# A state-space scan on one Trainium2 core: GpSimd's products written over the states, and one drive moved ahead of each

## The chip, the core and the metric

The kernel runs on one core of one Trainium2 chip. A core has TensorE (matmuls, which write to PSUM alone), VectorE, ScalarE, GpSimd and SyncE, which issues the DMAs here. Each engine works through its own instructions in order, and engines wait for one another by semaphores. The metric is the device time of one execution in microseconds (us); less is better. The median of three runs of the kernel before is 11921.99 us.

## The reference

The model is a convolution block with a selective scan (a state-space layer), and after it an attention and a feed-forward layer. What the change touches is the scan:

```python
def _selective_scan(u, delta, A, Bs, Cs, D):
    ...
    def step(hst, inp):
        u_i, dt_i, b_i, c_i = inp
        dA = jnp.exp(dt_i[..., None] * A)
        hst = dA * hst + (dt_i * u_i)[..., None] * b_i[:, :, None, :]
        y = jnp.einsum('bkdn,bkn->bkd', hst, c_i)
        return (hst, y)
    h0 = jnp.zeros((bb, k, d, n), u.dtype)
    _, ys = lax.scan(step, h0, (u_t, dt_t, b_t, c_t))
    return ys.transpose(1, 2, 3, 0) + D[None, :, :, None] * u
```

There are 8 images (b), 4 directions (k), 192 channels (d), 16 states (n) and 4096 positions. For each channel and state the decay exp(dt·A) multiplies the state and the drive dt·u·B is added; the state times C, summed over the 16 states, is the output y.

## The kernel before

The program has three phases: `phase_inputs`, `phase_scan` and `phase_outputs`. The change lies in `phase_scan`.

**Chunks and tiles.** A sequence (one image, one direction) is cut into NC = 4 chunks of T = 1024 positions. The 32 sequences make 128 chunks, done one after the other; a loop turn of the program holds 16 of them. A chunk's 192 × 16 rows make NS = 24 tiles of 128 × 1024, in eight triples. In the text **s9** is VectorE's scan of tile 9 (`scan`, L1019: state = decay × state before + drive), **w** is a product of states and C on VectorE (`weigh`, L1028) and **W** one on GpSimd (`weigh`, L1068); **D** is a drive that GpSimd makes (`drive`, L1059). A prime (s3′, D0′) means the next chunk's.

**Who makes what.** ScalarE makes each decay (`expo`, L851), two tiles ahead of the scan. Six triples are driven by GpSimd: 18 drives a chunk, in a ring of four places, so that drive p waits for the scan of the drive four before it. The triples 3 and 4 (tiles 9 to 14) are "turned": ScalarE scales a transposed copy (`scale_du`, L892), and TensorE transposes it back into PSUM (`turn_back`, L759). VectorE scans all 24 tiles. Of a driven triple it weighs the first two tiles itself, and GpSimd the third; the turned tiles are all GpSimd's. So GpSimd has 18 drives and 12 products a chunk. TensorE then sums the three products of a triple over the states (`reduce_states`, L779), "reduce(0)" to "reduce(7)".

**Places.** Tiles that VectorE weighs have their state in PSUM (`pd`). Those that GpSimd weighs are "kept" in SBUF: five places (`HOME`), two in `h` and three in `shared`. All products go to `hC`, six places by i % 6, so a product of triple j waits for reduce(j − 2).

**State over chunks.** At step i ScalarE first saves the last column of tile i (`save_state`, L859: carry), for the next chunk of the sequence; in a sequence's last chunk nothing is saved. Then it makes decay i + 2, and then what the tables STEPS, SCALE and SCALE_NEXT put there for the chunk to come. Step 22 also holds the copy of the chunk after next's projection out of PSUM (`copy_x_dbl`, L868), and step 23 begins with carry 23.

**TensorE's order.** In a chunk: reduce(0), `add_up` (L735 to L740, sixteen matmuls for the next chunk's step size), reduce(1), turn_back 9 and 10, reduce(2), turn_back 11 to 14, reduce(3) to reduce(6), and then `make_x_dbl` (L709, what `copy_x_dbl` reads), `turn_b`, `make_step`, reduce(7).

The wait that ties reduce(j) to GpSimd is

```python
pe.wait_ge(S.hc_pool, done(weighed_pool(n, 3 * j + 2)))
```

## Time and profile before

| | us |
|---|---|
| median of three runs | 11921.99 |
| lowest and highest run | 11921.44 and 11932.99 |
| the profiled execution | 11914.97 |
| its span, first to last instruction | 11913.1 |
| VectorE busy in it | 10609.2 (89%) |
| GpSimd busy | 9202.2 (77%) |
| TensorE busy (matmul) | 9362.5 (79%) |
| ScalarE busy | 8588.0 (72%) |

The profiled execution takes 11914.97 us, of which 1.9 us lie outside the span. The scan phase begins with VectorE's first scan at 840.46 us and lies in the stretch from 840 to 10350 us. The rest are the phases before and after it, which the change leaves alone. In a timeline row the columns are start, duration, engine, line, operation, output and inputs, and in brackets the idle time of the engine before it with what ended it; a row with "x3" merges three instructions. "L" numbers are lines of the kernel before.

### The profile page before, as it was taken

The page shows a single profiled execution, that of the slowest core. Times are in us where ns is not written, and L with a number is a line of the kernel's source. Part 1 is how long each engine was busy: PE and PEld are TensorE (multiplying, and loading weights), DVE is VectorE, ACT ScalarE, POOL GpSimd, SP SyncE. Part 2 cuts the span into 40 slices and gives each one's busy share as a digit, 9 for nine tenths or more (in the row PEclk, how much of TensorE's full clock was granted, in tenths as well). Part 3 has the DMA queues.
Part 4 walks back from the last instruction along what each step waited for, and adds up shares of the span by engine and source line. Part 5 has one row for each costly group of instructions (what it writes and reads, how often), then busy time and mean ns, then how long its engine had stood idle before and what let it go on. Part 6 is the DMA issues. An engine that isn't in the chain of part 4 may idle for free. (4 is left out here: it accounts for less than half of the span.)

```text
span 11913.1 us, 144039 instructions
## 1 busy us (share of the span) xinstructions
PE 9362.5 (79%) x34584; PEld 3295.2 (28%) x34584; DVE 10609.2 (89%) x6847; ACT 8588.0 (72%) x13829; POOL 9202.2 (77%) x3956
## 2 busy tenths in 40 slices
PE   8877777777777777777777777777777777598888
PEld 2322222222222222222222222222222222133333
DVE  6769999999999999999999999999999999866565
ACT  6767777777777777777777777777777777555555
POOL 0019999999999999999999999999999999611210
PEclk9988888888888888888888888888888888799998
DMA  3347777777777777777777777777777777643441
GB/s 106 116 132 181 179 183 172 180 182 182 173 178 183 179 173 182 181 181 173 183 182 181 173 178 183 178 174 183 179 183 173 186 187 190 156 104 94 106 106 48
DMA packets 577591, 1948.35 MB, mean 164 GB/s; under 512 B 106614, under 2 KB 111638, under 8 KB 562198
## 3 DMA queue, kind: packets, MB, share of 16 engines
q1 hardware_dynamic: 573714, 1938.65, 68.0%
q8 instruction: 265, 4.34, 0.2%
q14 instruction: 536, 4.39, 0.1%
q10 hardware_dynamic: 3076, 0.97, 0.1%
HBM read 1532.38 MB, written 406.85 MB: 163 GB/s over the span
## 5 line engine op out<-in xcount | busy, mean ns | idle before, releaser
L1059 POOL TENSOR_TENSOR dBu<-rep,shared 128x1024 f32<-128x1024 f32 x2304 | 5372.9, 2359 | 992.7 <-DMA rep<-dd_dram 867.6
L779 PE MATMUL py<-hC,fold 128*32 128x512 f32 x12288 | 2600.2, 767 | 1046.5 <-ACT y L926 617.8
L851 ACT ACTIVATE pd<-rep,a_now 128x1024 f32<-128x1024 f32 x2304 | 2561.1, 1112 | 454.9 <-DVE hC L1028 204.5
L1019 DVE TENSOR_TENSOR_SCAN pd<-pd,carry,dBu 128x1024 f32<-128x1024 f32 x1152 | 2698.4, 2342 | 8.2 <-ACT pd L851 7.1
L1068 POOL TENSOR_TENSOR hC<-shared 128x1024 f32<-128x1024 f32 x1024 | 2405.4, 2362 | 208.4 <-DVE shared L1019 196.0
L1028 DVE TENSOR_TENSOR hC<-pd,shared 128x1024 f32<-128x1024 f32 x1536 | 1881.3, 1225 | 341.3 <-PE py L779 178.2
L892 ACT ACTIVATE shared<-shared,turned_b 128x192 f32<-128x192 f32 x4096 | 1552.5, 442 | 15.5 <-ACT shared L879 5.4
L1068 POOL TENSOR_TENSOR hC<-h,shared 128x1024 f32<-128x1024 f32 x512 | 1200.5, 2355 | 208.3 <-DVE h L1019 200.8
L779 PEld LDWEIGHTS py<-hC,fold 128*32 128x32 f32 x12288 | 487.5, 129 | 2865.8 <-issue 2133.5
L759 PE MATMUL pd<-eye,shared 128*128 128x128 f32 x6144 | 856.9, 287 | 387.5 <-DVE h L1019 270.9
L1019 DVE TENSOR_TENSOR_SCAN shared<-pd,carry,dBu 128x1024 f32<-128x1024 f32 x384 | 899.3, 2342 | 0.0
L1019 DVE TENSOR_TENSOR_SCAN pd<-pd,dBu 128x1024 f32<-128x1024 f32 x384 | 876.3, 2282 | 20.1 <-ACT pd L851 18.9
L759 PEld LDWEIGHTS pd<-eye,shared 128*128 128x128 f32 x6144 | 693.8, 145 | 702.1 <-DVE h L1019 324.4
L1019 DVE TENSOR_TENSOR_SCAN shared<-shared,carry,pd 128x1024 f32<-128x1024 f32 x384 | 876.9, 2325 | 7.2 <-issue 1.7
L1738 POOL TENSOR_TENSOR shared<-shared 96x1024 f32<-96x1024 f32 x56 | 139.0, 2512 | 933.8 <-DMA shared<-y_dram 933.8
L727 PE MATMUL pp<-xdbl,w_dt 38*96 38x512 f32 x1024 | 752.5, 873 | 100.9 <-ACT turned_b L872 100.0
L735 PE MATMUL pp<-W,neg 97*96 97x512 f32 x1024 | 617.7, 688 | 15.6 <-ACT W L911 8.7
L851 ACT ACTIVATE shared<-rep,a_now 128x1024 f32<-128x1024 f32 x512 | 583.7, 1140 | 10.9 <-POOL hC L1068 2.7
L859 ACT ACTIVATE carry<-pd 128x1 f32<-128x1 f32 x1152 | 189.2, 164 | 534.7 <-DVE hC L1028 517.4
L740 PE MATMUL pp<-LG,eye 96*96 96x512 f32 x1024 | 491.6, 602 | 93.2 <-ACT LG L916 93.2
L767 PE MATMUL py<-u,w_skip 96*96 96x512 f32 x1024 | 563.7, 677 | 0.0
L736 PE MATMUL pp<-E,eye 96*96 96x512 f32 x1024 | 533.1, 601 | 0.0
(176 smaller groups left out, 13544.0 us busy)
## 6 DMA issues: line engine op xcount, KB each, us to landing
rep<-dd_dram SPq DMA_DIRECT2D x1024, 768.0 KB, 12.1
shared<-bc_dram SPq DMA_DIRECT2D x3584, 128.0 KB, 5.1
u<-u_dram SPq DMA_DIRECT2D x128, 768.0 KB, 5.7
dd_dram<-LG SPq DMA_DIRECT2D x256, 384.0 KB, 3.9
dd_dram<-RL SPq DMA_DIRECT2D x256, 384.0 KB, 4.3
y_dram<-y SPq DMA_DIRECT2D x256, 384.0 KB, 6.6
shared<-y_dram SPq DMA_DIRECT2D x63, 1536.0 KB, 16.0
u_dram<-shared SPq DMA_DIRECT2D x32, 1536.0 KB, 7.5
```

Of the source, the lines that this page charges most:

```text
L727: last = mm(pp[0:HALF, t2(t)], w_dt[:, half * HALF:(half + 1) * HALF], xdbl[:, t2(t)], start=True, stop=True)
L735: mm(pp[0:HALF, t2(t)], neg[:, :], W1[:, t2(t)], start=True, stop=False)
L736: mm(pp[0:HALF, t2(t)], eye, E[:, t2(t)], start=False, stop=False)
L759: last = nc.tensor.transpose(pd[:, i % 2, block_of(q)], turned_dbu[:, q, half * 3 + g, :, :], eye128[:, :])
L767: last = mm(py[0:HALF, t2(t)], w_skip[:, half, :], u[:, s, half, t2(t)], start=False, stop=False, skip_group_check=True)
L779: last = mm(py[32 * g:32 * g + 32, t2(t)], fold[:, :], hC[:, j % 2 * 3 + g, t2(t)], start=(j % 4 == 0), stop=(j % 4 == 3), skip_group_chec ...
L851: go(dst, rep[:, half, 0, g, :], ACT.Exp, scale=a_now[:, column(i)]).then_inc(S.exped, 1)
L892: go(turned_dbu[:, q, :, j, :], turned_du[:, q, :, :], ACT.Identity, scale=turned_b[:, s, q, j:j + 1]).then_inc(S.scaled, 1)
L1019: v.tensor_tensor_scan(turned(state(i), k), turned(decay, k), turned(drive, k), first, ALU.mult, ALU.add).then_inc(S.scanned, 1)
L1028: v.tensor_tensor(hC[:, i % 6, :], pd[:, i % 2, :], CC[:, r, :], ALU.mult).then_inc(S.hc_dve, 1)
L1059: nc.gpsimd.tensor_tensor(dBu[:, ring(c, p), :], rep[:, half, 1, g, :], BB[:, r, :], ALU.mult).then_inc(S.dbu, 1)
L1068: nc.gpsimd.tensor_tensor(hC[:, i % 6, :], kept(i), CC[:, r, :], ALU.mult).then_inc(S.hc_pool, 1)
```

## The change

1. GpSimd's products are written over the kept state itself, and TensorE sums them from there. There are six kept places in place of five (KEPT.index(i) % 6). A kept place is free again when the triple of the tile six kept tiles earlier has been reduced; `expo` of a turned tile and `scan` of a kept driven tile wait for that.
2. `hC` holds VectorE's twelve products a chunk alone, so its six places last three driven triples: a w waits for the reduce of the triple that was driven three triples before.
3. Since the product destroys the state, GpSimd waits for the carry of the tile before it weighs it (in chunks whose state is saved).
4. On GpSimd the third tile's product stands behind the first drive of the next triple: D6 before W2, D9 before W5, D15 before W17, D0′ before W20. W8 stays ahead of W9, W23 stays last in the chunk.
5. TensorE: turn_back 11 goes ahead of reduce(2), the second `skip` ahead of reduce(5).
6. ScalarE's tables: relu at step 2, copy_du at step 10, other counts of scalings.

```diff
-        h_own = sb("h", [128, 2, T])
+        h_own = sb("h", [128, 3, T])
...
         def kept(i):
 
-            slot = HOME[KEPT.index(i)]
-            return h_own[:, slot, :] if slot < 2 else h_shared[:, slot - 2, :]
+            slot = KEPT.index(i) % 6
+            return h_own[:, slot, :] if slot < 3 else h_shared[:, slot - 3, :]
+
+        def weighted(i):
+
+            return kept(i) if is_kept(i) else hC[:, place(i) // 3 % 3 * 2 + i % 3, :]
 
         def state(i):
 
             return kept(i) if is_kept(i) else pd[:, i % 2, :]
...
+        def kept_reduced(n, i):
+
+            before = KEPT.index(i) - 6
+            return (n + before // 12) * 8 + KEPT[before % 12] // 3 + 1
+
+        def weighted_reduced(n, i):
+
+            before = place(i) - 9
+            return (n + before // DRIVEN) * 8 + tile_at(before % DRIVEN) // 3 + 1
...
 
-        LEAD, AHEAD = 2, 12
+        LEAD, AHEAD = 2, 13
...
                 pe.wait_ge(S.hc_pool, done(weighed_pool(n, 3 * j + 2)))
                 for t in range(2):
                     for g in range(3):
-                        last = mm(py[32 * g:32 * g + 32, t2(t)], fold[:, :], hC[:, j % 2 * 3 + g, t2(t)],
+                        last = mm(py[32 * g:32 * g + 32, t2(t)], fold[:, :], weighted(3 * j + g)[:, t2(t)],
                                   start=(j % 4 == 0), stop=(j % 4 == 3), skip_group_check=True)
                 last.then_inc(S.reduced, 1)
...
                 reduce_states(n, 1)
                 turn_back(bk, c, 9)
                 turn_back(bk, c, 10)
+                turn_back(bk, c, 11)
                 reduce_states(n, 2)
-                turn_back(bk, c, 11)
                 turn_back(bk, c, 12)
...
                 reduce_states(n, 4)
                 if left:
                     add_up(n + 1, 1)
+                skip(n, s, 1)
                 reduce_states(n, 5)
-                skip(n, s, 1)
                 if left:
                     turn_du(n + 1, 1)
                 reduce_states(n, 6)
...
                 if is_turned(i):
-                    act.wait_ge(S.hc_pool, done(weighed_pool(*kept_before(n, i))))
-                    for count in kept_carried(bk, c, i):
-                        act.wait_ge(S.carried, done(count))
+                    act.wait_ge(S.reduced, done(kept_reduced(n, i)))
                     dst = kept(i)
...
             STEPS = {0: [(absolute, 0)],
-                     1: [(exp_abs, 0), (relu, 0)],
-                     2: [(one_plus, 0)],
+                     1: [(exp_abs, 0)],
+                     2: [(relu, 0), (one_plus, 0)],
                      5: [(log, 0)],
                      8: [(copy_delta, 0)],
-                     11: [(copy_du, 0)],
+                     10: [(copy_du, 0)],
                      13: [(absolute, 1), (exp_abs, 1)],
                      14: [(relu, 1), (one_plus, 1)],
                      17: [(log, 1)],
                      18: [(copy_delta, 1)],
                      20: [(copy_du, 1)]}
-            SCALE = {0: 3, 1: 1, 3: 3, 4: 2, 5: 7, 6: 3, 7: 1}
-            SCALE_NEXT = {20: 3, 21: 3, 22: 1, 23: 5}
+            SCALE = {0: 2, 2: 2, 3: 2, 4: 2, 5: 6, 6: 5}
+            SCALE_NEXT = {20: 4, 21: 3, 23: 6}
...
                     if is_kept(i):
-                        dve.wait_ge(S.hc_pool, done(weighed_pool(*kept_before(n, i))))
-                        for count in kept_carried(bk, c, i):
-                            dve.wait_ge(S.carried, done(count))
+                        dve.wait_ge(S.reduced, done(kept_reduced(n, i)))
...
                 dve.wait_ge(S.scanned, done(scanned(n, i)))
                 if i < 12:
                     dve.wait_ge(c_loaded[r], done((n + 1) * 64))
-                dve.wait_ge(S.reduced, done(n * 8 + i // 3 - 1))
-                v.tensor_tensor(hC[:, i % 6, :], pd[:, i % 2, :], CC[:, r, :], ALU.mult).then_inc(S.hc_dve, 1)
+                dve.wait_ge(S.reduced, done(weighted_reduced(n, i)))
+                v.tensor_tensor(weighted(i), pd[:, i % 2, :], CC[:, r, :], ALU.mult).then_inc(S.hc_dve, 1)
...
-            def weigh(n, i):
+            def weigh(bk, c, i):
                 half, r, g = where(i)
+                n = bk * NC + c
                 pool.wait_ge(S.scanned, done(scanned(n, i)))
                 if i < 12:
                     pool.wait_ge(c_loaded[r], done((n + 1) * 64))
-                pool.wait_ge(S.reduced, done(n * 8 + i // 3 - 1))
-                nc.gpsimd.tensor_tensor(hC[:, i % 6, :], kept(i), CC[:, r, :], ALU.mult).then_inc(S.hc_pool, 1)
+                if c < NC - 1:
+                    pool.wait_ge(S.carried, done(carries(bk, c, i)))
+                nc.gpsimd.tensor_tensor(kept(i), kept(i), CC[:, r, :], ALU.mult).then_inc(S.hc_pool, 1)
...
@@ -1074,14 +1069,20 @@
                 n = bk * NC + c
                 for j in range(8):
                     if is_turned(3 * j):
+                        if j == 3:
+                            weigh(bk, c, 8)
                         for i in range(3 * j, 3 * j + 3):
-                            weigh(n, i)
+                            weigh(bk, c, i)
                     else:
                         p = place(3 * j) + 3
                         if left or p < DRIVEN:
-                            for g in range(3):
-                                drive(n, c, p + g)
-                        weigh(n, 3 * j + 2)
+                            drive(n, c, p)
+                        if j not in (0, 5):
+                            weigh(bk, c, 3 * j - 1)
+                        if left or p < DRIVEN:
+                            drive(n, c, p + 1)
+                            drive(n, c, p + 2)
+                weigh(bk, c, NS - 1)
             chunk_loop(pool, body)
```

GpSimd at the end of a chunk, before: W20, then D0′, D1′, D2′ and W23.

```order
L1068 TENSOR_TENSOR hC<-shared 128x1024 [waits reduced]
L1054 ISA
L1059 TENSOR_TENSOR dBu<-rep,shared 128x1024 [waits scanned,b_loaded0,rep_loaded0]
L1058 REGISTER_ALU
L1059 TENSOR_TENSOR dBu<-rep,shared 128x1024 [waits scanned]
L1058 REGISTER_ALU
L1059 TENSOR_TENSOR dBu<-rep,shared 128x1024 [waits scanned]
L1064 REGISTER_ALU
L1067 REGISTER_ALU [waits scanned]
L1068 TENSOR_TENSOR hC<-shared 128x1024 [waits reduced]
```

Now: D0′, W20, D1′, D2′, W23.

```order
L1051 REGISTER_ALU [waits b_loaded0,rep_loaded0]
L1052 TENSOR_TENSOR dBu<-rep,shared 128x1024 [waits scanned]
L1062 REGISTER_ALU [waits scanned]
L1063 TENSOR_TENSOR shared<-shared 128x1024 [waits carried]
L1051 REGISTER_ALU
L1052 TENSOR_TENSOR dBu<-rep,shared 128x1024 [waits scanned]
L1051 REGISTER_ALU
L1052 TENSOR_TENSOR dBu<-rep,shared 128x1024 [waits scanned]
L1058 REGISTER_ALU
L1062 REGISTER_ALU [waits scanned]
L1063 TENSOR_TENSOR shared<-shared 128x1024 [waits carried]
```

W20 has moved behind D0′, and both products wait for `carried` where they waited for `reduced`.

GpSimd at the start of the next chunk, before: D3′, D4′, D5′ and W2′.

```order
L1059 TENSOR_TENSOR dBu<-rep,shared 128x1024 [waits scanned,b_loaded1]
L1058 ISA
L1059 TENSOR_TENSOR dBu<-rep,shared 128x1024 [waits scanned]
L1058 REGISTER_ALU
L1059 TENSOR_TENSOR dBu<-rep,shared 128x1024 [waits scanned]
L1064 REGISTER_ALU
L1067 ISA [waits c_loaded0,scanned]
L1068 TENSOR_TENSOR hC<-h,shared 128x1024 [waits reduced]
```

Now:

```order
L1052 TENSOR_TENSOR dBu<-rep,shared 128x1024 [waits scanned,b_loaded1]
L1051 ISA
L1052 TENSOR_TENSOR dBu<-rep,shared 128x1024 [waits scanned]
L1051 REGISTER_ALU
L1052 TENSOR_TENSOR dBu<-rep,shared 128x1024 [waits scanned]
L1051 REGISTER_ALU [waits b_loaded2]
L1052 TENSOR_TENSOR dBu<-rep,shared 128x1024 [waits scanned]
L1062 ISA [waits c_loaded0,scanned]
L1063 TENSOR_TENSOR h<-h,shared 128x1024 [waits carried]
```

D6′ (the drive that waits for `b_loaded2`) has come ahead of W2′.

ScalarE at steps 22 and 23, before: the decay of tile 0′, the copy of the projection, one scaling, carry 23, the decay of tile 1′.

```order
L851 ACTIVATE pd<-rep,a_now 128x1024 [waits hc_dve,rep_loaded0]
L864 REGISTER_ALU
L865 ISA [waits pe_x]
L866 ISA [waits bc_stored]
L868 ACTIVATE xdbl<-pp 38x1024 [waits b_turned,pe_dt]
L891 ISA
L892 ACTIVATE shared<-shared,turned_b 128x6x32 [waits scaled]
L856 REGISTER_ALU
L859 ACTIVATE carry<-shared 128x1 [waits scanned]
L851 ACTIVATE pd<-rep,a_now 128x1024 [waits scanned]
```

Now:

```order
L846 ACTIVATE pd<-rep,a_now 128x1024 [waits hc_dve,rep_loaded0]
L859 REGISTER_ALU
L860 ISA [waits pe_x]
L861 ISA [waits bc_stored]
L863 ACTIVATE xdbl<-pp 38x1024 [waits b_turned,pe_dt]
L851 REGISTER_ALU
L854 ACTIVATE carry<-shared 128x1 [waits scanned]
L846 ACTIVATE pd<-rep,a_now 128x1024 [waits scanned]
```

Carry 23, the carry before the last decay row, still stands behind the copy of the projection (`xdbl<-pp`); the scaling between them is gone.

## Rows read from the trace of the kernel before

**Rows 1.** Windows: the scan stretch alone, busy us (and count) by engine.

```profile
core 0: us, PE busy (x) PEld busy (x) DVE busy (x) ACT busy (x) POOL busy (x), PEclk, DMA share, GB/s
840.00:10350.00 9510.00, 7356.40 (x28600) 2565.23 (x28598) 9062.97 (x4862) 7183.79 (x11791) 8928.73 (x3839) 0.86 0.76 179
```

**Rows 2.** Page, part 5: products on VectorE and GpSimd.

```profile
L1068 POOL TENSOR_TENSOR hC<-shared 128x1024 f32<-128x1024 f32 x1024 | 2405.4, 2362 | 208.4 <-DVE shared L1019 196.0
L1028 DVE TENSOR_TENSOR hC<-pd,shared 128x1024 f32<-128x1024 f32 x1536 | 1881.3, 1225 | 341.3 <-PE py L779 178.2
...
L1738 POOL TENSOR_TENSOR shared<-shared 96x1024 f32<-96x1024 f32 x56 | 139.0, 2512 | 933.8 <-DMA shared<-y_dram 933.8
```

**Rows 3.** Waits: us in total, times, longest us.

```profile
DVE hC L1028 <- PE py L779: 178.2, 70, 5.2
...
ACT xdbl L868 <- PE pp L709: 56.7, 70, 11.1
```

**Rows 4.** Timeline of VectorE, 4181 to 4223 us: start, us, engine, line, [idle before].

```profile
4181.41 2.28 DVE L1019 TENSOR_TENSOR_SCAN shared<-pd,dBu 128x1024 f32<-128x1024 f32 x1
...
4191.73 2.28 DVE L1019 TENSOR_TENSOR_SCAN shared<-pd,dBu 128x1024 f32<-128x1024 f32 x1
...
4201.16 2.34 DVE L1019 TENSOR_TENSOR_SCAN h<-pd,carry,dBu 128x1024 f32<-128x1024 f32 x1
4203.78 2.36 DVE L1019 TENSOR_TENSOR_SCAN pd<-pd,carry,dBu 128x1024 f32<-128x1024 f32 x1 [0.29 <-ACT pd L851]
...
4220.31 2.34 DVE L1019 TENSOR_TENSOR_SCAN shared<-pd,carry,dBu 128x1024 f32<-128x1024 f32 x1
4222.75 4.58 DVE L1019 TENSOR_TENSOR_SCAN shared<-shared,carry,pd 128x1024 f32<-128x1024 f32 x2
```

**Rows 5.** Timeline of GpSimd, 4184 to 4257 us.

```profile
4184.20 2.34 POOL L1068 TENSOR_TENSOR hC<-shared 128x1024 f32<-128x1024 f32 x1
4186.51 6.98 POOL L1059 TENSOR_TENSOR dBu<-rep,shared 128x1024 f32<-128x1024 f32 x3
4194.17 2.35 POOL L1068 TENSOR_TENSOR hC<-shared 128x1024 f32<-128x1024 f32 x1 [0.68 <-DVE shared L1019]
4196.48 6.99 POOL L1059 TENSOR_TENSOR dBu<-rep,shared 128x1024 f32<-128x1024 f32 x3
4203.66 2.35 POOL L1068 TENSOR_TENSOR hC<-h,shared 128x1024 f32<-128x1024 f32 x1 [0.18 <-PE py L779]
...
4235.41 4.70 POOL L1068 TENSOR_TENSOR hC<-shared 128x1024 f32<-128x1024 f32 x2
...
4256.62 2.35 POOL L1068 TENSOR_TENSOR hC<-shared 128x1024 f32<-128x1024 f32 x1 [0.29 <-issue]
```

**Rows 6.** Timeline of TensorE, 4186 to 4222 us.

```profile
4186.60 3.43 PE L779 MATMUL py<-hC,fold 128*32 128x512 f32 x12 [0.80 <-POOL hC L1068]
4189.96 3.62 PE L709 MATMUL pp<-u,w_x 96*38 96x512 f32 x8
...
4208.17 3.64 PE L779 MATMUL py<-hC,fold 128*32 128x512 f32 x12 [4.55 <-ACT y L926]
...
4219.68 1.92 PE L779 MATMUL py<-hC,fold 128*32 128x512 f32 x12
4221.53 2.27 PE L759 MATMUL pd<-eye,shared 128*128 128x128 f32 x16
```

**Rows 7.** Timeline of ScalarE, 4193 to 4239 us.

```profile
4193.85 1.02 ACT L868 ACTIVATE xdbl<-pp 38x1024 f32<-38x1024 f32 x1 [0.53 <-PE pp L709]
...
4195.11 0.19 ACT L859 ACTIVATE carry<-shared 128x1 f32<-128x1 f32 x1
...
4201.24 1.13 ACT L892 ACTIVATE shared<-shared,turned_b 128x192 f32<-128x192 f32 x3
...
4202.46 1.12 ACT L851 ACTIVATE pd<-rep,a_now 128x1024 f32<-128x1024 f32 x1
...
4238.45 0.19 ACT L859 ACTIVATE carry<-shared 128x1 f32<-128x1 f32 x1
```

More of the change, by code:

```diff
@@ L440, in phase_scan @@
         KEPT = tuple(i for i in range(NS) if TRIPLES[i // 3][1] == 3 or i % 3 == 2)
-        HOME = (0, 1, 2, 3, 4, 0, 1, 2, 3, 4, 2, 3)
         def is_kept(i):
```

12 lines of the change are left out of this document (removed).

## The prediction, made before the changed kernel was run

> **What bounds the kernel now.** I read the scan stretch first, by itself [rows 1]: of 9510 us VectorE is busy 9062.97 and GpSimd 8928.73, at a mean granted TensorE clock of 0.86. So 95% and 94%: VectorE sets the pace, and GpSimd, which makes its drives and takes a third of its tiles, is almost as full. Per chunk (128 of them) VectorE has 70.8 us of work in 74.3 us, so that 3.5 us a chunk are all that any change of waits can win. Next the products [rows 2]: those on VectorE have 341.3 us of idle time before them, 178.2 of it behind TensorE's reduce, in 70 waits of at most 5.2 us [rows 3]. They are w15 in the main, which needs a place in `hC` that reduce(3) has to free. That is the one large wait that the change can take away.
>
> Then one chunk's end in the four timelines, to see what follows on what. VectorE ends s20 at 4181.41 + 2.28 = 4183.69 [rows 4]. GpSimd begins W20 at 4184.20 [rows 5]; reduce(6) starts at 4186.60, as W20 ends, and takes 3.43 us; make_x_dbl is next on TensorE and ends at 4189.96 + 3.62 = 4193.58 [rows 6]. ScalarE, which has waited 0.53 us for it (such waits come 70 times, [rows 3]), copies it until 4194.87, and saves carry 23 at 4195.11 [rows 7]. GpSimd's W23 does not care: it starts at 4194.17, 0.16 us after s23 ends (4191.73 + 2.28) [rows 4, 5]. W2′ follows at 4203.66 [rows 5], and reduce(0) at 4208.17, having waited for ScalarE's copy of y [rows 6]. From there TensorE is without a gap through add_up and reduce(1) (4219.68) to turn_back 9 (first half of the row at 4221.53, so done at 4222.66), and s9 starts at 4222.75 [rows 4, 6]. s8 ended 0.1 us before that, at 4220.31 + 2.34 = 4222.65 [rows 4]. So **reduce(0) to s9 is 14.58 us without slack**, and every us by which reduce(0) comes later is a us on VectorE.
>
> **The change part by part.**
>
> *Places.* w15 will wait for reduce(0), and s17 for reduce(3), since tile 9 held its place. s17 stands behind w15, s16 and w16, 1.225 + 2.34 + 1.225 = 4.8 us later [rows 2, 4], and the longest wait was 5.2 [rows 3]; at most 0.4 us of a wait could come back, 70 × 0.4 = 28. copy_du, a step earlier, lets make_step and so reduce(3) come sooner. I take the whole **178.2 us as won**; the bound below is 150.
>
> *W20 behind D0′.* D0′ waits for s20, as W20 did, so it takes W20's place: 4184.20 to 4186.51, and W20 starts at 4186.51, **2.31 us later** [rows 5]. Reduce(6), make_x_dbl and the copy shift with it: the copy ends at 4194.87 + 2.31 = 4197.18. What covered that before was 0.5 us of nothing on ScalarE; it was waiting already.
>
> *W23 behind the carry.* Carry 23 is behind that copy on ScalarE. With its 0.19 us it is made at about 4197.4, and W23 starts then instead of at 4194.17: **3.2 us later**. Behind W23 on GpSimd stand D3′ to D6′ and W2′: one drive more than before. At 6.98 / 3 = 2.33 us each [rows 5], W2′ starts 5 × 2.33 = 11.6 us after W23, at 4209.0, and ends at 4211.3. D6′ itself waits for s2′ (ended 4203.50, [rows 4]), long done at 4206.7. reduce(0) therefore starts at 4211.4 where it started at 4208.17 [rows 6], and s9 moves by the same 3.2 us. Drives D3′ to D5′ are later by 3.2 us too, but the first of them is due at s3′ (4203.78) and would be ready at 4197.4 + 4.66 = 4202.1: hidden.
>
> *ScalarE late at steps 23 to 1.* The decay of tile 3′ ended at 4202.46 + 1.12 = 4203.58 and s3′ started 0.2 us later, after 0.29 of waiting [rows 4, 7]. It shifts by 2.31 less one scaling that step 0 no longer has (1.13 / 3 = 0.38, [rows 7]): 1.9 us. That stall lies ahead of s9 in the same chunk, so it is inside the 3.2 us, not added. Where W23 waits for no carry (the last chunk of a sequence), it is the 1.9 us that remain.
>
> *W14 behind carry 14.* W14 is the second product of the row at 4235.41, so it started at 4237.76 [rows 5]; carry 14 is ready at 4238.45 + 0.19 = 4238.64 [rows 7]. That is 0.9 us of new wait on GpSimd, and behind it products and drives follow closely up to W20, with 0.29 us of idle time ahead of it [rows 5]. So D0′, and with it the whole chain, is another **0.6 us** late. With W9 to W13 the carry comes right behind the scan, and costs nothing that GpSimd doesn't make up at W14.
>
> *Products in place.* They cost 2362 ns now [rows 2]. The nearest GpSimd rows written over an input are the sums at L1738: 2512 ns, on 96 partitions, behind a DMA [rows 2]. I take no difference; the upper end is 0.15 us for each of the two products on the chain (W23, W2), 96 × 0.3 = 29 us.
>
> *TensorE's reordering and ScalarE's tables* beyond what stands above: turn_back 11 ahead of reduce(2), skip ahead of reduce(5). skip now fills a stretch in which reduce(5) waits for W17, itself 2.31 us later. Nothing that VectorE waits for hangs on either: 0.
>
> *The clock.* reduce(6) took 3.43 us and reduce(0) 3.64, the same twelve matmuls as reduce(1) in 1.92 [rows 6]: the low level of 1.2 GHz after idle time, the high one of 2.4 behind a long run. In the changed order TensorE stands idle 2.3 us longer ahead of reduce(6). The Trainium skill ("TensorE: Matmul & The Clock Gate", Part 1) says that the half clock is the default and activity releases it, so that a longer idle time makes it likelier that reduce(6) runs wholly at the low level. By that rule reduce(6) costs 0.2 us more, as reduce(0) shows, and the sum would be 96 × 0.2 = 20 us higher. I leave it in the range.
>
> **The sum.** 96 chunks follow one whose state is saved: 96 × (3.2 + 0.6) = 365. 32 − 1 = 31 follow a sequence's last chunk, 7 of them at a turn of the loop, where I count nothing: 24 × 1.9 = 46. Cost 411, gain 178: **+233 us**. The profiled execution is 11914.97, so 12148; it lies 7 us below the runs' median, so 12155 on the median's scale.
>
> **The rivals.**
>
> *A, faster: only the wait goes.* If TensorE ran reduce(6) and make_x_dbl at its high level, they would need 1.92 + 1.8 in place of 3.43 + 3.62 us [rows 6], 3.3 us less, and carry 23 would be there before s23 ends. Then s9 is not late, and 178.2 us are won: 11922 − 178 = 11744. Deciding is whether the copy ends before 4194. Against it: make_x_dbl is at 3.62 us though it comes right behind reduce(6). For it: the gap is on the busiest engine. The Trainium skill ("Perfetto Trace Analysis", Optimization Strategy) says to find the gaps of that engine and what blocks it; by that alone this case is the answer.
>
> *B, almost the same: reduce(0) does not carry the delay.* reduce(0) had 4.55 us of idle time before it [rows 6]. If add_up got through faster, or was not in VectorE's way, the ScalarE delay alone would count: 127 × 1.9 − 178 = +63, 11985. Against it: the 14.58 us from reduce(0) to s9 are unbroken.
>
> *C, slower still: GpSimd's lateness feeds itself.* W20 waits for D0′, W23 for W20 over TensorE and ScalarE, and the next W20 for W23. That round is 28 products and drives at 2.33 and 8.6 us from W20's end (4188.8) to W23's start (4197.4): 73.8 us. It decides once it is longer than the chunk itself, which comes to about 76 by my sum; so not in the typical chunk. But where make_step is slow, carry 14 comes later, and with 1.4 us instead of 0.6 in every chunk, and the two small upper ends, the sum is 77 + 20 + 29 higher: 12281.
>
> **Chances and range.** Forecast 0.55, C 0.17, B 0.16 (half of it within the bound for no change, as the gain may be larger or a part of the 1.9 us hidden), A 0.12. A measurement of this kernel can tell about 0.2%, 24 us, from no change. Faster 0.12, same 0.08, slower 0.80. Eight times in ten the time lies between B's and C's: 11970 to 12300.
>
> **What would show it.** Right: w's wait for TensorE (178.2) is gone; a new wait of GpSimd's product for ScalarE's carry, some 3 us for W23 in three of four chunks; ScalarE's copy of the projection waits about 2.5 us in nearly every chunk, where it was 0.5; s9 waits for turn_back 9 (TensorE) in most chunks, and s3 or s1 for a decay; reduce(0) starts on GpSimd's product and no longer on y; VectorE's busy time in the scan is unchanged. Wrong: W23 starting within 0.5 us of s23's end, or s9 without a wait. If both hold the time is A's. If W23 is late and s9 is not, it is B's.

## The result, and the profile after

The changed kernel takes **12330.42 us** (median of four runs, 12325.5 to 12342.22), the kernel before beside it 11927.49: ratio 1.0342, 95% interval 1.0329 to 1.0355. That is **+403 us** where +233 were forecast, slower as forecast, and 30 us above the upper end of the range.

VectorE's groups come first (columns: shapes and count, busy us, mean ns, and the idle time ahead with what ended it). Line numbers are the changed kernel's: scan L1012, w L1021, W L1063, drive L1052, decay L846, carry L854, copy of the projection L863, copy of y L921, turn_back L756, reduce L776.

```profile
L1012 DVE TENSOR_TENSOR_SCAN pd<-pd,carry,dBu 128x1024 f32<-128x1024 f32 x1152 | 2700.6, 2344 | 207.9 <-ACT pd L846 206.5
L1021 DVE TENSOR_TENSOR hC<-pd,shared 128x1024 f32<-128x1024 f32 x1536 | 1880.7, 1224 | 175.2 <-DMA shared<-bc_dram 44.4 <-DVE pd L1012 26.0 <-issue 6.4
...
L1012 DVE TENSOR_TENSOR_SCAN shared<-shared,carry,pd 128x1024 f32<-128x1024 f32 x288 | 664.0, 2333 | 219.1 <-PE pd L756 189.3 <-ACT shared L846 17.8 <-issue 11.9
...
L1012 DVE TENSOR_TENSOR_SCAN shared<-pd,dBu 128x1024 f32<-128x1024 f32 x96 | 219.1, 2282 | 106.7 <-ACT pd L846 106.7
```

The w group answers to [rows 2]: its 178.2 us behind TensorE's reduce are gone, as the change meant, and 341.3 us of idle time are 175.2. Three other groups wait now: scans of tiles in `pd` for a decay, the scan of tile 9 for turn_back (TensorE), and, in the form without a carry, which only the first chunk of a sequence has, a scan into `shared` for a decay. The list of waits shows who is behind that (us in total, times, longest):

```profile
POOL shared L1063 <- ACT carry L854: 586.5, 265, 5.4
...
ACT xdbl L863 <- PE pp L706: 482.2, 128, 12.0
...
DVE pd L1012 <- ACT pd L846: 260.6, 243, 3.7
...
DVE shared L1012 <- PE pd L756: 195.4, 92, 2.9
...
DVE shared L1012 <- ACT pd L846: 109.7, 29, 4.0
```

ScalarE's copy waits 482.2 us for make_x_dbl where it waited 56.7 [rows 3], in all 128 chunks; GpSimd's products in `shared` wait 586.5 for a carry (those in `h` 110.7 more), which they didn't wait for at all.

One passage from chunk to chunk, GpSimd first (s20 ended at 4941.40, s23 at 4951.72):

```profile
4943.84 2.37 POOL L1063 TENSOR_TENSOR shared<-shared 128x1024 f32<-128x1024 f32 x1
4946.16 4.68 POOL L1052 TENSOR_TENSOR dBu<-rep,shared 128x1024 f32<-128x1024 f32 x2
4955.84 2.35 POOL L1063 TENSOR_TENSOR shared<-shared 128x1024 f32<-128x1024 f32 x1 [5.01 <-ACT carry L854]
4958.15 9.29 POOL L1052 TENSOR_TENSOR dBu<-rep,shared 128x1024 f32<-128x1024 f32 x4
4967.40 2.36 POOL L1063 TENSOR_TENSOR h<-h,shared 128x1024 f32<-128x1024 f32 x1
```

W20 starts 2.44 us behind s20, W23 4.12 us behind s23 (0.16 in [rows 4] and [rows 5]), then four drives and W2′, which ends at 4969.76. TensorE, between W20 and the copy, and at reduce(0):

```profile
4946.26 1.07 PE L776 MATMUL py<-hC,fold 128*32 128x512 f32 x2 [2.75 <-POOL shared L1063]
...
4949.82 4.58 PE L706 MATMUL pp<-u,w_x 96*38 96x512 f32 x8
...
4969.81 1.07 PE L776 MATMUL py<-hC,fold 128*32 128x512 f32 x2 [7.42 <-POOL h L1063]
```

ScalarE in the same passage, behind two rows of the steps 14 and 15 before it, which are read further down:

```profile
4925.53 1.02 ACT L921 ACTIVATE y<-py 96x1024 f32<-96x1024 f32 x1 [3.29 <-PE py L776]
...
4928.59 1.12 ACT L846 ACTIVATE pd<-rep,a_now 128x1024 f32<-128x1024 f32 x1
...
4954.65 1.02 ACT L863 ACTIVATE xdbl<-pp 38x1024 f32<-38x1024 f32 x1 [3.62 <-PE pp L706]
4955.57 0.19 ACT L854 ACTIVATE carry<-shared 128x1 f32<-128x1 f32 x1
```

And VectorE: s17, then s1′ and s9′ of the next chunk.

```profile
4929.91 2.29 DVE L1012 TENSOR_TENSOR_SCAN shared<-pd,dBu 128x1024 f32<-128x1024 f32 x1 [3.99 <-ACT pd L846]
...
4956.98 2.36 DVE L1012 TENSOR_TENSOR_SCAN pd<-pd,carry,dBu 128x1024 f32<-128x1024 f32 x1 [1.57 <-ACT pd L846]
...
4984.61 4.58 DVE L1012 TENSOR_TENSOR_SCAN shared<-shared,carry,pd 128x1024 f32<-128x1024 f32 x2 [2.44 <-PE pd L756]
```

W20 (4943.84), reduce(6) (4946.26), make_x_dbl (4949.82 to 4954.40), the copy (4954.65), carry 23 (4955.57), W23 (4955.84), W2′ (to 4969.76), reduce(0) (4969.81), s9 (4984.61): that is the forecast's chain, link by link.

**VectorE's lost time by tile.** For every run I took from VectorE's records the start of each instruction less the end of the one before it (plus the 0.085 us by which neighbours overlap), added up over the 128 chunks. "d1" is the second product of delta and u, behind s20. Waits that are alike in every kernel (w6 has 71 to 77 us in each) are not listed. All in us:

| kernel | time | s1 | s2 | s3 | s9 | s11 | w15 | s16 | s17 | other |
|---|---|---|---|---|---|---|---|---|---|---|
| before | 11927 | 2 | 36 | 18 | 21 | 28 | 196 | 0 | 1 | |
| after | 12330 | 192 | 52 | 68 | 234 | 1 | 26 | 22 | 112 | |
| e1 copy behind carry 23 | 12150 | 0 | 226 | 71 | 13 | 1 | 26 | 34 | 150 | |
| e2 W20 first | 12039 | 15 | 38 | 37 | 269 | 1 | 26 | 7 | 23 | |
| e3 W2 first | 12292 | 171 | 48 | 66 | 38 | 1 | 26 | 66 | 260 | |
| e4 old sequence | 11923 | 11 | 34 | 18 | 4 | 1 | 26 | 20 | 130 | s12, s13 51 |
| e5 y at 16 | 12314 | 20 | 39 | 22 | 121 | 1 | 26 | 72 | 0 | d1 361 |
| e6 e4 + y at 16 | 12163 | 12 | 40 | 18 | 2 | 1 | 26 | 2 | 0 | d1 409 |
| e7 before + new sequence | 12240 | 142 | 52 | 113 | 28 | 102 | 173 | 0 | 0 | |
| e8 before + carry waits | 12370 | 28 | 33 | 35 | 22 | 413 | 192 | 0 | 1 | |
| e9 e4 + y at 15 | 11765 | 4 | 36 | 11 | 3 | 1 | 26 | 21 | 0 | s12, s13 25 |
| e10 e8 + turn_back 11 | 11860 | 11 | 37 | 70 | 28 | 1 | 52 | 0 | 0 | s12 41 |
| e11 e4, transposes twice | 11919 | 4 | 39 | 14 | 3 | 18 | 26 | 0 | 22 | s12, s13 171 |
| e12 after, transposes twice | 12411 | 217 | 56 | 66 | 251 | 3 | 26 | 0 | 21 | s12, s13 134 |
| e13 after + y at 15 | 12245 | 228 | 46 | 75 | 192 | 1 | 26 | 46 | 0 | |
| e14 before + y at 15 | 12493 | 341 | 56 | 167 | 26 | 18 | 234 | 0 | 0 | |
| e15 before + TensorE's order + y at 15 | 11991 | 10 | 39 | 61 | 21 | 1 | 219 | 0 | 0 | |

From before to after the columns change by +469 (s1, s2, s3, s9), −27 (s11), −170 (w15) and +134 (s16, s17): +406 of the +411 by which the profiled spans differ (11913.1 to 12323.7). So the table holds nearly the whole loss, and each experiment is read by its columns.

### The profile page after: what moved, and what is told of

It is laid out like the page before. It is cut to its first block and busy times, and to the rows that moved or that the text cites. A ratio compares the mean times of both kernels' runs of the same rounds, so it can differ in the third digit from the quotient of the medians.

```text
span 12323.7 us, 142978 instructions
## 1 busy us (share of the span) xinstructions
PE 9286.7 (75%) x34584; PEld 3271.5 (27%) x34584; DVE 10631.1 (86%) x6847; ACT 8558.6 (69%) x13829; POOL 9189.5 (75%) x3956
## 5 line engine op out<-in xcount | busy, mean ns | idle before, releaser
L1052 POOL TENSOR_TENSOR dBu<-rep,shared 128x1024 f32<-128x1024 f32 x2304 | 5375.4, 2360 | 1027.8 <-DMA rep<-dd_dram 889.2
L776 PE MATMUL py<-hC,fold 128*32 128x512 f32 x6144 | 2123.1, 829 | 1323.8 <-POOL h L1063 896.4
L1012 DVE TENSOR_TENSOR_SCAN pd<-pd,carry,dBu 128x1024 f32<-128x1024 f32 x1152 | 2700.6, 2344 | 207.9 <-ACT pd L846 206.5
L846 ACT ACTIVATE pd<-rep,a_now 128x1024 f32<-128x1024 f32 x2304 | 2560.8, 1112 | 393.2 <-DVE hC L1021 173.5
L1063 POOL TENSOR_TENSOR shared<-shared 128x1024 f32<-128x1024 f32 x768 | 1808.2, 2362 | 689.0 <-ACT carry L854 586.5
L1021 DVE TENSOR_TENSOR hC<-pd,shared 128x1024 f32<-128x1024 f32 x1536 | 1880.7, 1224 | 175.2 <-DMA shared<-bc_dram 44.4
L1063 POOL TENSOR_TENSOR h<-h,shared 128x1024 f32<-128x1024 f32 x768 | 1802.7, 2356 | 113.8 <-ACT carry L854 110.7
L776 PE MATMUL py<-shared,fold 128*32 128x512 f32 x3072 | 1424.4, 775 | 0.0
L776 PE MATMUL py<-h,fold 128*32 128x512 f32 x3072 | 1212.3, 682 | 176.5 <-POOL h L1063 100.6
L756 PE MATMUL pd<-eye,shared 128*128 128x128 f32 x6144 | 830.0, 282 | 473.2 <-DVE shared L1012 317.5
L776 PEld LDWEIGHTS py<-hC,fold 128*32 128x32 f32 x6144 | 364.0, 134 | 2694.9 <-issue 1317.5
L1012 DVE TENSOR_TENSOR_SCAN pd<-pd,dBu 128x1024 f32<-128x1024 f32 x384 | 877.4, 2285 | 59.6 <-ACT pd L846 54.2
L756 PEld LDWEIGHTS pd<-eye,shared 128*128 128x128 f32 x6144 | 669.4, 142 | 783.9 <-DVE shared L1012 477.3
L1012 DVE TENSOR_TENSOR_SCAN shared<-shared,carry,pd 128x1024 f32<-128x1024 f32 x288 | 664.0, 2333 | 219.1 <-PE pd L756 189.3
L1012 DVE TENSOR_TENSOR_SCAN shared<-pd,carry,dBu 128x1024 f32<-128x1024 f32 x288 | 674.4, 2342 | 3.0 <-ACT pd L846 3.0
L1012 DVE TENSOR_TENSOR_SCAN h<-pd,carry,dBu 128x1024 f32<-128x1024 f32 x288 | 674.4, 2342 | 0.0
L1012 DVE TENSOR_TENSOR_SCAN h<-h,carry,pd 128x1024 f32<-128x1024 f32 x288 | 652.4, 2318 | 0.3 <-issue 0.2
L706 PE MATMUL pp<-u,w_x 96*38 96x512 f32 x1024 | 539.5, 675 | 37.1 <-DMA u<-u_dram 36.1
```

Of the source, the lines that this page charges most:

```text
L706: last = mm(pp[0:XD, t2(t)], w_x[:, half, :], u[:, s, half, t2(t)], start=(half == 0), stop=(half == 1))
L756: last = nc.tensor.transpose(pd[:, i % 2, block_of(q)], turned_dbu[:, q, half * 3 + g, :, :], eye128[:, :])
L776: last = mm(py[32 * g:32 * g + 32, t2(t)], fold[:, :], weighted(3 * j + g)[:, t2(t)], start=(j % 4 == 0), stop=(j % 4 == 3), skip_group_ch ...
L846: go(dst, rep[:, half, 0, g, :], ACT.Exp, scale=a_now[:, column(i)]).then_inc(S.exped, 1)
L1012: v.tensor_tensor_scan(turned(state(i), k), turned(decay, k), turned(drive, k), first, ALU.mult, ALU.add).then_inc(S.scanned, 1)
L1021: v.tensor_tensor(weighted(i), pd[:, i % 2, :], CC[:, r, :], ALU.mult).then_inc(S.hc_dve, 1)
```

## The experiments

**e1, the copy behind the carry**

```diff
-                        if left >= 2 and i == 22:
+                        if left >= 2 and i == 23:
                             copy_x_dbl(n + 2)
```

> Only ScalarE's order is changed, at one place: the copy of the projection (x_dbl) goes from step 22 to step 23, behind carry 23 and the decay of tile 1'. Theory 1 (chain over the carry: W20 late, reduce(6) and make_x_dbl late, the copy late, carry 23 behind it, so W23, W2', reduce(0) and s9 late): W23 starts within 0.5 us of s23's end, where it waited 3.6 us at the median of the three chunks of four that keep their state; s9's wait for turn_back 9 (195 us) falls below 80. The copy itself stays as late as it was, since TensorE sets it, so the wait for a decay at s1 (192 us) moves to s2 and s3 in part. In sum s20 to s9 moves by some 1.9 us in every chunk in place of 4.15, 3.58 and 5.69 in three of four: gain 32 x (2.3 + 1.7 + 3.8) = 250 us, to 12080 us (12000 to 12150). Theory 2 (GpSimd itself is late, by the products behind the drives and in place, and the carry is only the last of what it waits for): W23's wait changes its name and W23 does not come earlier; 12290 to 12340.

12149.98 us, ratio 1.0195 (1.0166 to 1.0224). Theory 1: W23 starts 0.31 us behind s23, s9's wait falls from 234 to 13. The copy is as late as before, and the wait for a decay goes from s1 to s2 (226), more of it than I had counted; so 180 us came, at the edge of the range.

**e2, W20 ahead of the drive**

```diff
+                        if j == 7:
+                            weigh(bk, c, 20)
                         if left or p < DRIVEN:
                             drive(n, c, p)
-                        if j not in (0, 5):
+                        if j not in (0, 5, 7):
                             weigh(bk, c, 3 * j - 1)
```

> Only GpSimd's product of tile 20 goes back ahead of the next chunk's first drive; the waits for the carry and the other five places stay as in the change. Theory 1 (chain from W20): reduce(6) comes 2.3 us earlier, so the copy's wait for make_x_dbl falls from 3.8 us to about 1.5 and W23's wait for its carry from 3.6 us to 1.3. Each of the 120 passages from chunk to chunk gains up to 2.3 us: -240, to 12090 us (12050 to 12150). Theory 2 (the wait for the carry as such is the cost, whatever is ahead of it): W23's wait stays above 3 us, 12290 or more. A rival on the other side: the first drive, 2.3 us later, is missed by s0', and VectorE gets a new wait at s0 of up to 120 x 1 us.

12038.63 us, ratio 1.0093 (1.0069 to 1.0118), 11 us under the range: 292 us of the 403 by one product moved back by one drive. s1 to s3 are almost as before. s9 still waits (269): W2′ stands behind its drive, and W23 starts 2.4 to 2.9 us late. s17's wait went as well (23), which I had not expected.

**e3, W2 ahead of the drive**

```diff
+                        if j == 1:
+                            weigh(bk, c, 2)
                         if left or p < DRIVEN:
                             drive(n, c, p)
-                        if j not in (0, 5):
+                        if j not in (0, 1, 5):
                             weigh(bk, c, 3 * j - 1)
```

> Only GpSimd's product of tile 2 goes back ahead of the drive that the change put before it (so W23 is followed by three drives and W2', not by four). Theory 1: reduce(0) follows W2' at once, so it starts 2.33 us earlier, and so does turn_back 9: s9's 195 us of waiting for it go down to 20 to 60, while W23's wait for its carry and the copy's wait for make_x_dbl stay as they are (some 3.6 and 3.8 us), and so does the wait for decays at s1. About -170 us: 12160 us (12110 to 12220). Theory 2 (ScalarE's late decays at s1 to s3 set the pace, s9's wait lies beside them): the 195 us turn up as a wait elsewhere before s20, 12280 to 12340.

12291.52 us, ratio 1.0299 (1.0271 to 1.0327), a miss: 39 us for 170. That is theory 2's figure, though s1 to s3, which it named as the reason, wait about as before (285 us for 312). s9 stopped waiting as theory 1 expected (38). But VectorE's groups show a new wait at the scans into `shared`:

```profile
L1012 DVE TENSOR_TENSOR_SCAN shared<-pd,carry,dBu 128x1024 f32<-128x1024 f32 x288 | 675.0, 2344 | 225.6 <-ACT carry L854 166.6 <-ACT pd L846 58.9
...
L1012 DVE TENSOR_TENSOR_SCAN shared<-shared,carry,pd 128x1024 f32<-128x1024 f32 x288 | 663.5, 2332 | 22.6 <-PE pd L756 13.1 <-issue 6.4 <-ACT shared L846 0.8
```

s17 rose from 112 to 260: it now waits in 68 of the 96 chunks that follow a saved state, where s9 had waited before. What comes free at s9 is lost at s17. That made s17 a question of its own.

**e4, GpSimd's sequence of the kernel before**

```diff
+                        if j not in (0, 5):
+                            weigh(bk, c, 3 * j - 1)
                         if left or p < DRIVEN:
                             drive(n, c, p)
-                        if j not in (0, 5):
-                            weigh(bk, c, 3 * j - 1)
```

> GpSimd's sequence of drives and products is that of the kernel before; the products stay in place, the waits for the carries and the orders of TensorE and ScalarE stay as in the change. Theory 1 (the order starts the chain, the carry passes it on): without the order the copy's wait falls to about 0.5 to 1.5 us, W23's wait to about 1 us, s9's wait below 60 us, and nearly all of the loss goes: 11960 us (11900 to 12040). Theory 2 (the in-place product or the wait for the carry costs by itself): 12100 to 12330.

11923.42 us, ratio 0.9993 (0.9981 to 1.0005). Without the new sequence on GpSimd the whole loss is gone; in-place products and waits for the carry, with TensorE's and ScalarE's new orders, come out even. But even is not the 178 us that the places were to bring: s17 waits 130 us here.

**e5 and e6, the copy of y at step 16, in the changed kernel and in e4**

```diff
-                    if i == 14:
+                    if i == 16:
                         copy_y(n, 0)
```

> The changed kernel with ScalarE's copy of the first half of y at step 16 in place of 14, nothing else. In one chunk of four s17 waits 3.5 us for ScalarE (112 us in all): reduce(3) is 5 us later there, and the copy, which waits for it, holds up the decays behind it. Theory 3 (ScalarE's queue behind that copy): s17's wait falls below 30 us, and the time by about 100: 12230 us (12190 to 12270). Rival (the place: s17 writes where tile 9's weighted states stood, which reduce(3) reads): s17 waits for TensorE by name in place of ScalarE, as long as now; 12300 to 12340. On the other side: reduce(4), which needs the copied y's place, comes up to 5 us later and with it add_up and delta's step, so that W or s20 wait: up to 12400.

> GpSimd's sequence of the kernel before (as in e4) and the copy of y at step 16 (as in e5). In e4 s17 still waits 130 us in all. Theory 3: that goes, 11923 - 110 = 11813 us (11780 to 11860), about 1% under the kernel before. Rival (the place): 11900 to 11940.

12313.8 us, ratio 1.0333 (1.0309 to 1.0358), and 12163.2 us, 1.0201 (1.0178 to 1.0224). In both s17's wait is gone: it is ScalarE's queue behind the copy, not the place. Both times are misses all the same, by what I had named for e5 as the other side. e6 pays 409 us at d1. e5 pays 361 there, and gains only 17 us although s1 to s3 and s9 fall from 546 to 202. reduce(4) and add_up wait for the copy of y, delta for add_up, and VectorE for delta (e6's group):

```profile
L995 DVE TENSOR_TENSOR RL<-pp,u 96x1024 f32<-96x1024 f32 x256 | 309.3, 1208 | 451.3 <-ACT LG L916 451.3
```

**e7 and e8, the two parts alone in the kernel before**

```diff
                     if is_turned(3 * j):
+                        if j == 3:
+                            weigh(n, 8)
                         for i in range(3 * j, 3 * j + 3):
...
-                            for g in range(3):
-                                drive(n, c, p + g)
-                        weigh(n, 3 * j + 2)
+                            drive(n, c, p)
+                        if j not in (0, 5):
+                            weigh(n, 3 * j - 1)
+                        if left or p < DRIVEN:
+                            drive(n, c, p + 1)
+                            drive(n, c, p + 2)
+                weigh(n, NS - 1)
```

> The kernel before with GpSimd's new sequence alone: products in their own places, no wait for a carry, TensorE and ScalarE as before. Theory 1: W20 and with it the copy of the projection are 2.3 us late, W23 is not (it waits for no carry). W2' ends behind one drive more, at about the time at which reduce(0) started anyway. So s20 to s9 grows by ScalarE's lateness at s1 to s3 alone, 1.9 us in 120 passages: +230, 12155 us (12090 to 12200), s9 waiting little (below 80 us). Theory 4 (the sequence does nothing without the carry): 11930 to 11980.

12240.36 us, ratio 1.026 (1.023 to 1.0291). s1 and s3 take 235 us more, near the forecast for ScalarE's lateness; s9 doesn't wait. What I had missed is s11, 74 more, and with it the time is 40 us above the range.

```diff
-            def weigh(n, i):
+            def weigh(bk, c, i):
...
                 pool.wait_ge(S.reduced, done(n * 8 + i // 3 - 1))
+                if c < NC - 1:
+                    pool.wait_ge(S.carried, done(carries(bk, c, i)))
...
```

> The kernel before with GpSimd's waits for the carries alone (each product of the first three chunks of four also waits for its tile's carry; its place, the sequence and all else as before). Theory 1 (the wait costs only where the chain before it is late): W23 starts 0.9 us later, hidden by reduce(0)'s wait for y; W14 0.6 us later, carried to W20: 96 x 0.6 = 58, so 11985 us (11930 to 12030). Rival (the wait as such is the cost): 12100 or more.

12370.22 us, ratio 1.0366 (1.0336 to 1.0396): the rival's figure, and at first sight it says that the wait itself is the cost. The group that waits says where:

```profile
L1019 DVE TENSOR_TENSOR_SCAN h<-h,carry,pd 128x1024 f32<-128x1024 f32 x192 | 440.2, 2334 | 299.5 <-PE pd L759 258.1 <-issue 41.5
```

That is s11, waiting for turn_back 11 (the same scan without a carry, a smaller group, brings s11 to 413). In the order of the kernel before turn_back 11 stands behind reduce(2), which waits for W8; W8 starts 1.5 to 2 us behind s8 here, where it was 0.16 to 0.3. W8's lateness is not all: TensorE now pauses 3.1 us ahead of reduce(2) at the median (1.4 in the kernel before), and reduce(2) takes over 2.4 us in 103 chunks of 128 (in 16 before), 3.63 at the median in place of 1.92. Of the 413 us 388 lie in these 103 chunks.

**e10, e8 with TensorE's turn_back 11 ahead of reduce(2)**

```diff
                 turn_back(bk, c, 10)
-                reduce_states(n, 2)
                 turn_back(bk, c, 11)
+                reduce_states(n, 2)
```

> The kernel before with the waits for the carries (as in e8) and TensorE's turn_back 11 ahead of reduce(2), as the change has it. In e8 s11 waited 413 us for turn_back 11, which stood behind reduce(2) and so behind GpSimd's W8, itself 1.5 to 2 us later. Theory 5 (the carry waits make GpSimd late, and turn_back 11 is where that reaches VectorE): s11's wait falls below 60 us and the time to 11985 (11930 to 12050). Rival (the late GpSimd reaches VectorE anyway, at w15 or s17): 12200 or more.

11860.24 us, ratio 0.9951 (0.9936 to 0.9965): 510 us for one move, theory 5, and better than expected. With the waits for the carry the kernel is no slower than before once TensorE doesn't put GpSimd ahead of VectorE's next tile. Whether the waits cost anything beside that move is not shown: the move without them was not run. Even w15 waits only 52 us, with its place as it was.

**e11 and e12, turn_back 11 to 14 issued twice, in e4 and in the changed kernel**

```diff
-                for q in range(TB):
+                for q in tuple(range(TB)) * (2 if i in (11, 12, 13, 14) else 1):
```

The question was why reduce(3) is late where s17 waits. TensorE's windows in such a chunk of the changed kernel (5 us each; busy time and count of matmuls, weight loads, VectorE, ScalarE, GpSimd, then the granted clock, the DMA share and GB/s):

```profile
4905.00:4910.00 5.00, 3.94 (x30) 2.32 (x31) 5.00 (x4) 3.51 (x6) 5.00 (x3) 1.00 0.63 185
4910.00:4915.00 5.00, 3.06 (x25) 2.49 (x23) 5.00 (x3) 3.21 (x5) 4.35 (x3) 0.92 0.49 138
4915.00:4920.00 5.00, 5.00 (x8) 1.54 (x7) 5.00 (x3) 2.26 (x3) 3.77 (x2) 0.50 1.02 211
```

and its rows from there on (make_step, skip, reduce(3)), with the same three in the next chunk:

```profile
4915.18 3.73 PE L724 MATMUL pp<-xdbl,w_dt 38*96 38x512 f32 x4
4918.84 3.73 PE L764 MATMUL py<-u,w_skip 96*96 96x512 f32 x4
4922.49 2.88 PE L776 MATMUL py<-shared,fold 128*32 128x512 f32 x12
...
4995.87 1.95 PE L724 MATMUL pp<-xdbl,w_dt 38*96 38x512 f32 x4
4997.76 1.96 PE L764 MATMUL py<-u,w_skip 96*96 96x512 f32 x4
4999.64 1.92 PE L776 MATMUL py<-shared,fold 128*32 128x512 f32 x12
```

After transposes with gaps, in which TensorE waits for scans, the granted clock goes to 0.50, the level of 1.2 GHz, and the three steps take 10.2 us, from 4915.18 to 4925.37, where the next chunk's take 5.7. In the changed kernel reduce(3) takes over 2.4 us in 28 of 128 chunks, all of them first chunks of a sequence; in the kernel before in 34, spread over all four. These are the chunks that wait: 109 of the 112 us at s17 lie in the 28, and in the kernel before 167 of the 196 us at w15 lie in the 34. The runs above agree: the skip ahead of reduce(3) takes over 2.4 us in 29 chunks of the changed kernel, in 76 of e3, where s17 waits 260 us, and in 6 of e2, where it waits 23.

> e4 (GpSimd's old sequence) with the eight transposes of each of turn_back 11 to 14 issued twice, to the same place: the result is the same, and TensorE is busy 1 us more in each of the four gaps in which it waits for a scan. Theory 6 (s17's wait is TensorE's low clock level after these gaps): make_step, skip and reduce(3) take 1.95, 1.96 and 1.92 us in every chunk (in the slow ones 3.7, 3.7 and 2.9), reduce(3) ends 9 us behind s11 in all, s17's 130 us fall below 30: 11923 - 100 = 11823 us (11790 to 11880). Rival (the stretch is late for another reason, and 4 x 1 us more of TensorE's time comes on top): 11980 or more.

> The changed kernel with the transposes of turn_back 11 to 14 issued twice, as in e11, and nothing else. Theory 6 (clock): in the one chunk of four in which s9 does not wait for TensorE, s17's 3.5 us go, 112 us in all, while the chain from W20 to s9 stays: 12230 us (12190 to 12270). Rival: 12310 or more.

11919.09 us, ratio 0.9997 (0.9989 to 1.0006), and 12410.64 us, 1.0415 (1.0399 to 1.0431). The clock's part is as expected: reduce(3) over 2.4 us in no chunk of either run, s17 down to 22 and 21. The times are not: e11 lies between its two forecasts, e12 in its rival's range. The second set of transposes is paid for at s12 and s13, 171 us where e4 has 51, and 134 where the changed kernel has none. I had taken the gaps as free, but turn_back can only start when a scan has freed its half of `pd`, and the next scan stands close behind it. In e11:

```profile
L1012 DVE TENSOR_TENSOR_SCAN h<-h,carry,pd 128x1024 f32<-128x1024 f32 x288 | 665.3, 2338 | 111.3 <-PE pd L756 69.6 <-ACT carry L854 25.5 <-ACT h L846 12.0
```

**e9, e4 with the copy of y at step 15** (the diffs of e4 and e5, with `i == 15` in place of 16)

> GpSimd's old sequence (as in e4) and the copy of the first half of y at step 15 in place of 14 (e6 had 16, and paid 409 us at the second delta times u, as reduce(4) and the sum behind it waited for that copy). At step 15 the decay of tile 17 stands ahead of the copy, so s17's 130 us of e4 should go; reduce(4) comes about 3.0 us later where e6 had 5.9, and there 2.7 us of that were covered (5.9 less the 3.2 that were paid): about 0.3 us a chunk remain, 40 us. So 11923 - 130 + 40 = 11835 us (11790 to 11900). Rival (nothing is covered at TensorE): 128 x 3.0 more, above 12050.

**11764.51 us, ratio 0.9866 (0.9851 to 0.9882): 1.3% under the kernel before**, faster than both kernels and than I expected. s17's wait is gone and nothing has come in its place. TensorE still falls to the low level: reduce(3) takes over 2.4 us in 43 chunks. It costs nothing, because decay 17 now stands ahead of the copy that waits for reduce(3). And reduce(6) takes 1.92 us where it took 3.3 to 3.6 (at the median); in the chunk at 4755 us TensorE works from reduce(4), at 4755.25, to reduce(6), at 4771.01, with one gap, of 0.77 us. reduce(4), which waits for the later copy, takes 2.93 us in place of 1.92.

```profile
L1012 DVE TENSOR_TENSOR_SCAN pd<-pd,carry,dBu 128x1024 f32<-128x1024 f32 x1152 | 2698.9, 2343 | 18.6 <-ACT pd L846 18.3
L1021 DVE TENSOR_TENSOR hC<-pd,shared 128x1024 f32<-128x1024 f32 x1536 | 1881.1, 1225 | 175.2 <-DMA shared<-bc_dram 44.3 <-DVE pd L1012 26.0 <-issue 6.4
```

**e13, e14 and e15, the copy at 15 alone: in the changed kernel, in the kernel before, and in the kernel before with TensorE's two moves**

> The changed kernel with the copy of the first half of y at step 15, one step later, and nothing else: the term of the prediction that was too small (at most 28 us coming back at s17, where 112 came), by itself. Theory 3 (s17 waits for the decay behind that copy): the 112 us go. Beside that reduce(4) comes later, and in e6 and e9, where it did, reduce(6) ran in 1.92 us in place of 3.5; if so here, the chain over the carry is 1.7 us shorter in 96 passages, 160 us more. So 12220 us by the first alone, 12060 by both (12030 to 12240). Rival (the copy at 15 gains only in GpSimd's old sequence): 12300 or more.

> The kernel before with the copy of the first half of y at step 15: is the gain of e9 (156 us under the kernel before) that of the copy's place alone, or does it need the change's six places? Theory 1 with 3: w15's 196 us are waits for reduce(3) itself, which reads the place that w15 writes, and no order on ScalarE changes that: 11900 us (11850 to 11940). Rival (the copy alone is what gains): 11740 to 11800.

> The kernel before with TensorE's two moves of the change (turn_back 11 ahead of reduce(2), the second skip ahead of reduce(5)) and the copy of y at step 15; products in their old places, GpSimd's sequence and ScalarE's tables as before, no wait for a carry. In e14 the copy alone cost 565 us, and the trace shows why: the second skip ended at s20, the load of the next u waits for it and landed 6 us later, so make_x_dbl waited 376 us for it in all. Theory 7 (TensorE's second skip ahead of reduce(5) is what lets the copy move): make_x_dbl's wait for that load falls below 130 us as in e9, the decays' waits at s1 to s3 below 100, and w15's wait of some 200 us stays, since it waits for reduce(3)'s place: 11900 us (11860 to 11960). Rival A (the places are worth nothing): w15's wait goes too, 11740 to 11790 as e9. Rival B (another wait replaces it): above 12050.

e13: 12245.24 us, ratio 1.0263 (1.0248 to 1.0278), 85 us under the changed kernel and 5 above the range. s17's 112 us are gone, as theory 3 has it, and part of them is lost again at s1 and s16 (36 and 24 us more). reduce(6) does not get faster here (3.5 us at the median), so the second half of the expectation fell.

e14: 12493.24 us, ratio 1.047 (1.0445 to 1.0496), neither theory. Three views tell why: TensorE's list of waits, TensorE's timeline, and SyncE's, whose row is the issue of a load.

```profile
PE pp L709 <- DMA u<-u_dram: 376.1, 94, 36.0
```

```profile
5060.83 1.96 PE L767 MATMUL py<-u,w_skip 96*96 96x512 f32 x4
...
5069.29 5.32 PE L709 MATMUL pp<-u,w_x 96*38 96x512 f32 x8 [3.99 <-DMA u<-u_dram]
```

```profile
5063.12 0.33 SPq L581 DMA_DIRECT2D u<-u_dram  x1
```

The second skip reads u, the load of the next u into the same place waits for that skip, and lands 6 us later; make_x_dbl needs it. With reduce(4) a step later and skip behind reduce(5), the load is what make_x_dbl waits for, and the decays behind the copy are late (s1 and s3, 341 and 167). w15 keeps its wait, as theory 1 had it.

e15: 11991.02 us, ratio 1.0044 (1.0028 to 1.006), 31 us above the range. With both TensorE moves s1 to s3 are down to 110, make_x_dbl still waits 197.6 us for the load by the list of waits (130 expected, 117.2 in e9), and w15 keeps 219. w15 waits 219 us in e15 and 26 in e9: 193 of the 227 us between the two times. e15 also lacks the change's tables, its waits for the carry and its in-place products. What removes the wait in e9 is the places, since reduce(3) is slow there in 43 chunks (33 in e15) and w15 waits in none of them for it. They are not the only way: in e10, with the old places, reduce(3) is slow in 6 chunks, and w15 waits 52 us. The rest between e15 and e9 is not split further.

## Why the forecast was right in sign and short in size

**Places, 178.2 won.** The wait at w15 went: 170 us in the table. **Wrong was the sentence behind it: "at most 0.4 us of a wait could come back, 70 × 0.4 = 28".** I had counted s17 behind w15 by VectorE's own instructions, as if the place were the only tie to reduce(3). There is a second: ScalarE's copy of y at step 14 waits for the same reduce(3), and decay 17 is behind it in the queue. The copy ran at 4925.53 after 3.29 us of waiting, decay 17 until 4929.71, s17 at 4929.91. 134 us came back at s16 and s17, where the forecast bounded it by 28 and put 0 into its sum; moving the copy took s17's wait (112 us, 130 in e4) away in all four kernels with it (e5, e6, e9, e13).

**What makes reduce(3) late, the clock.** I looked for the low level at reduce(6) and priced it at 20 us. reduce(6) did what I said (3.43 to about 3.6 us). The costly place was make_step, skip and reduce(3), 4.5 us in the chunk shown. That was what w15 waited for in the kernel before as well (167 of 196 us in those 34 chunks); I read the waits as a matter of places alone, and so did not ask who else would wait in such a chunk. The Trainium skill ("TensorE: Matmul & The Clock Gate", Part 1) has the half clock as the default that activity releases; e11 and e12 agree, where more transposes ahead kept reduce(3) at 1.92 us in all chunks.

**The chain, 411 forecast, 469 measured.** From s20's end to s9 I forecast 3.8 us more in three passages of four and 1.9 in the fourth; the medians grew by 4.15, 3.58, 5.69 and 1.20. The links hold: W2′ ends 13.92 us behind W23's start (13.9 by the forecast), reduce(0) to s9 takes 14.80 (14.58). The two largest have make_x_dbl at 4.57 and 4.72 us (medians) in place of 3.62, which the forecast had taken over unchanged. That is the clock again, at a place to which I gave no price: in the passage shown the granted clock is 0.50 during reduce(6) and 0.79 during make_x_dbl, where the kernel before has 1.00 during make_x_dbl (4189.96 to 4193.58 us). e1 and e2 each cut a link and gained 180 and 292 us.

**Carry 14, 0.6.** W14 starts 1.3 us behind s14 where it was 0.3, and 3.3 in the first chunks of a sequence, where step 13, ahead of carry 14, waits for the late make_step. It is inside the 469.

**In place, nothing.** 2362 and 2356 ns for one, 2362 before: right.

**TensorE's moves, 0.** Not quite: they won the 27 us at s11. e15, with products and places as before, waits 1 us there. I had also not named what they cover: with the waits for the carry the place of turn_back 11 makes 510 us (e8 and e10), and with the copy of y at step 15 the two moves make 502 (e14 and e15).

The sum as it came: 233 + 58 (chain) + 134 (s16, s17) + 8 (places, 170 for 178) − 27 (s11) = 406. Of the rivals B fell at s9's 234 us. A's condition, reduce(6) and make_x_dbl faster, did not come in the changed kernel. A also misread a row: make_x_dbl's 3.62 us were the high level already (granted clock 1.00), and it takes 3.62 in e9 too, where reduce(6) takes 1.92; so 1.5 of A's 3.3 us were to be had. e9's gain is near A's figure (156 us under the kernel before run beside it), but reduce(6) at 1.92 us is not enough for it: e15 has that in 123 of 128 chunks, and is 0.4% above the kernel before. C named a later carry 14, and that came (1.0 us in place of 0.6), but not the copy of y, which was the larger part. Not settled is why the low level strikes ahead of reduce(3) in some chunks and not in others with like gaps.
